# A graph convolution and an LSTM in one kernel: spans of 417 steps in place of 313, other PSUM banks for the gather, kept sums in halves, stores in pairs

## What was changed

The time steps are taken in three windows (417, 417, 416) in place of four, with three live sets of gates (two in sweep 0) in place of four (three). The first sums of sweep 5 are kept gate pair by gate pair. The products `agg1` take PSUM banks in another order, and the own term of block f is computed after the gather of block f+1. Three of the ten output tiles are summed with x by TensorE and copied by ScalarE. Output tiles are stored two at a time, and the queue waits for them after it has read the flag.

```diff
-        WIN = 313
-        WINS = [(0, 313), (313, 313), (626, 312), (938, 312)]
+        WIN = 417
+        WINS = [(0, 417), (417, 417), (834, 416)]
...
-        LIVE = 4
-        FIRST_LIVE = 3
+        LIVE = 3
+        FIRST_LIVE = 2
...
-        later = itertools.cycle(range(BANKS))
+        later = itertools.cycle([2, *held[:3], 1, 0, held[3], spare])
         for product in all_of("agg1", K * B) + all_of("y2", T) + [("size", 1)]:
             put(product, next(later))
...
+        SUMMED_BY_PE = (5, 7, 9)
+        OWN = 4 * ((KEEP * U + Q) % 2)
...
-            for t in range(T):
-                wait_emptied(sp, "out", t)
+            for t in range(0, T, 2):
+                for m in range(t, t + 2):
+                    wait_emptied(sp, "out", m)
                 for a, b in ROWS_SPLIT:
-                    sp.dma_start(out_v[a:b, t, :], out_rows[a:b, t, :]).then_inc(stored, 16)
-            sp.wait_ge(stored, 16 * T * len(ROWS_SPLIT))
+                    sp.dma_start(out_v[a:b, t:t + 2, :], out_rows[a:b, t:t + 2, :]).then_inc(stored, 16)
             sp.wait_ge(flag_ready, 1)
...
+            sp.wait_ge(stored, 16 * T // 2 * len(ROWS_SPLIT))
...
+            def own_columns(f):
+
                 pe.wait_ge(h0_scaled, K)
                 pe.wait_ge(folded21, K)
                 for k in range(K):
...
                 for f in range(K):
                     gather_columns(2, f, 1)
+                    if f > 0:
+                        own_columns(f - 1)
+            own_columns(K - 1)
...
-                for late in range(2):
-                    pe.wait_ge(oper_ready, min(KEEP * U, KEEP * U + i + 1 - Q * (2 - late)))
-                    for q in range(4):
-                        for part in range(2):
-                            for k in range(K - 1, K) if late else range(K - 1):
-                                mm = nc.tensor.matmul(ps[:, half + q, 0:w], w_part[part][:, k, q, j * P:(j + 1) * P],
-                                                      oper[FIRST][:, k, a:a + w], start=(part == 0 and k == 0),
-                                                      stop=(part == 1 and k == K - 1))
-                mm.then_inc(unit_summed if i < Q else first_summed, 1)
...
+                for q in range(4):
+                    if q % 2 == 0:
+                        if i == Q:
+                            pe.wait_ge(z_added, n + 1 - U)
+                        else:
+                            pe.wait_ge(first_kept, 2 * (i - Q) - 1 + q // 2)
+                    for part in range(2):
+                        for k in range(K):
+                            mm = nc.tensor.matmul(ps[:, OWN + q, 0:w], w_part[part][:, k, q, j * P:(j + 1) * P],
+                                                  oper[FIRST][:, k, a:a + w], start=(part == 0 and k == 0),
+                                                  stop=(part == 1 and k == K - 1))
+                    if q % 2:
+                        mm.then_inc(first_summed, 1)
...
-                dve.wait_ge(first_summed, i - Q + 1)
-                nc.vector.scalar_tensor_tensor(out=z, in0=ps[:, 0:4, 0:w], scalar=1.0 / WEIGHT_SCALE, in1=z,
-                                               op0=ALU.mult, op1=ALU.add).then_inc(first_kept, 1)
+                for m in range(2):
+                    dve.wait_ge(first_summed, 2 * (i - Q) + m + 1)
+                    nc.vector.scalar_tensor_tensor(out=z[:, 2 * m:2 * m + 2, :], in0=ps[:, OWN + 2 * m:OWN + 2 * m + 2, 0:w],
+                                                   scalar=1.0 / WEIGHT_SCALE, in1=z[:, 2 * m:2 * m + 2, :],
+                                                   op0=ALU.mult, op1=ALU.add).then_inc(first_kept, 1)
...
+                if t in SUMMED_BY_PE:
+                    wait_bank(pe, "out", t)
+                    pe.wait_ge(x_back, 16 * len(ROWS_SPLIT))
+                    nc.tensor.matmul(bank("out", t)[0:R, :], ident[0:R, 0:R], xr[:, t, :], start=True, stop=False)
```

More of the change, by code:

```diff
@@ L234, in gnn_lstm_kernel @@
         tc = sb("tc", [P, K])
-        change = sb("change", [P, 3, U])
+        change = sb("change", [P, 3, 4 * K])
         worst = sb("worst", [P, 3])
@@ L561, in _ @@
                     sp.dma_start(out_v[:, t, :], xr[:, t, :]).then_inc(stored, 16)
-                sp.wait_ge(stored, 16 * T * (len(ROWS_SPLIT) + 1))
+                sp.wait_ge(stored, 16 * T // 2 * len(ROWS_SPLIT) + 16 * T)
+            sp.wait_ge(stored, 16 * T // 2 * len(ROWS_SPLIT))
         @block.gpsimd
@@ L872, in first_products @@
                 j, a, w = span_of(i)
-                half = 4 * (n % 2) if i < Q else 0
-                if i <= Q:
+                if i < Q:
                     pe.wait_ge(z_added, n + 1 - U)
[L876 to L879, removed]
-                for late in range(2):
-                    pe.wait_ge(oper_ready, min(KEEP * U, KEEP * U + i + 1 - Q * (2 - late)))
-                    for q in range(4):
-                        for part in range(2):
-                            for k in range(K - 1, K) if late else range(K - 1):
-                                mm = nc.tensor.matmul(ps[:, half + q, 0:w], w_part[part][:, k, q, j * P:(j + 1) * P],
-                                                      oper[FIRST][:, k, a:a + w], start=(part == 0 and k == 0),
-                                                      stop=(part == 1 and k == K - 1))
@@ L888, in first_products @@
-                mm.then_inc(unit_summed if i < Q else first_summed, 1)
+                    if is_laid(n - 2):
+                        pe.wait_ge(unit_gated, 2 * n - 3)
+                    for late in range(2):
+                        pe.wait_ge(oper_ready, KEEP * U + i + 1 - Q * (2 - late))
+                        for q in range(4):
+                            for part in range(2):
+                                for k in range(K - 1, K) if late else range(K - 1):
+                                    mm = nc.tensor.matmul(ps[:, 4 * (n % 2) + q, 0:w],
+                                                          w_part[part][:, k, q, j * P:(j + 1) * P],
+                                                          oper[FIRST][:, k, a:a + w], start=(part == 0 and k == 0),
+                                                          stop=(part == 1 and k == K - 1))
@@ new lines, in first_products @@
+                    mm.then_inc(unit_summed, 1)
+                    return
+                for q in range(4):
+                    if q % 2 == 0:
[3 more added lines that the diff above has]
+                            pe.wait_ge(first_kept, 2 * (i - Q) - 1 + q // 2)
+                    for part in range(2):
+                        for k in range(K):
+                            mm = nc.tensor.matmul(ps[:, OWN + q, 0:w], w_part[part][:, k, q, j * P:(j + 1) * P],
+                                                  oper[FIRST][:, k, a:a + w], start=(part == 0 and k == 0),
+                                                  stop=(part == 1 and k == K - 1))
+                    if q % 2:
+                        mm.then_inc(first_summed, 1)
@@ L897, in second_products @@
                     for k in range(j):
-                        mm = nc.tensor.matmul(ps[:, 4 + q, 0:w], w_part[0][:, k, q, j * P:(j + 1) * P],
+                        mm = nc.tensor.matmul(ps[:, 4 - OWN + q, 0:w], w_part[0][:, k, q, j * P:(j + 1) * P],
                                               oper[SECOND][:, k, a:a + w], start=(k == 0), stop=(k == j - 1))
@@ L918, in unit @@
                 done = s * U + i % Q + 1 if sw.frozen else n + 1
-                pe.wait_ge(z_added, n + 1 - U)
+                pe.wait_ge(z_added, n + 1 - U + (n == (KEEP + 1) * U))
                 if is_laid(n - 2) and not laid_by_act(n):
@@ L948, in _ @@
             all_sweeps(pe, unit, (0,), {KEEP: lambda: pe.wait_ge(started, 3), LAST: lambda: pe.wait_ge(ident_ready, 1)})
-            pe.wait_ge(z_added, LAST * U + 2)
-            pe.wait_ge(unit_gated, 2 * len(SWEEPS) * U)
             for t in range(T):
+                if t == 0:
+                    pe.wait_ge(z_added, LAST * U + 1)
+                    pe.wait_ge(unit_gated, 2 * len(SWEEPS) * U - 2)
+                elif t == BANKS // 2:
+                    pe.wait_ge(z_added, LAST * U + 2)
+                    pe.wait_ge(unit_gated, 2 * len(SWEEPS) * U)
+                if t in SUMMED_BY_PE:
+                    wait_bank(pe, "out", t)
+                    pe.wait_ge(x_back, 16 * len(ROWS_SPLIT))
+                    nc.tensor.matmul(bank("out", t)[0:R, :], ident[0:R, 0:R], xr[:, t, :], start=True, stop=False)
                 pe.wait_ge(hidden_ready, (LAST - KEEP) * U + Q * (K - 1) + 1
                            + sum((t + 1) * R > a for a, _ in WINS[1:]))
-                tile_to_rows("out", t, hT)
+                if t in SUMMED_BY_PE:
+                    for k in range(K):
+                        mm = nc.tensor.matmul(bank("out", t)[0:R, k * P:(k + 1) * P], hT[:, k, t * R:(t + 1) * R],
```

(32 more changed lines are left out.)

## What the kernel has to compute

```python
def _gcn2_layer(h, h0, src, dst, norm, w1, w2, b, layer):
    x = h * norm
    agg = jax.ops.segment_sum(x[src], dst, num_segments=h.shape[0])
    agg = agg * norm
    f = agg * (1.0 - ALPHA)
    f0 = h0 * ALPHA
    rst = (1.0 - beta) * f + beta * (f @ w1) + (1.0 - beta) * f0 + beta * (f0 @ w2) + b
    return jax.nn.relu(rst)
...
def step(carry, x_t):
    h_prev, c_prev = carry
    combined = jnp.concatenate((x_t, h_prev), axis=1)
    f_t = jax.nn.sigmoid(combined @ W_f + b_f)
    i_t = jax.nn.sigmoid(combined @ W_i + b_i)
    c_tilde = jnp.tanh(combined @ W_c + b_c)
    c_t = f_t * c_prev + i_t * c_tilde
    o_t = jax.nn.sigmoid(combined @ W_o + b_o)
    h_t = o_t * jnp.tanh(c_t)
...
x = x + _L0_gnn_ref(_layernorm(x, axis=-1), src, dst, ...)
x = x + _L0_ffn_ref(_layernorm(x, axis=-1)[None], ...)[0]
```

## Baseline

| what | before |
|---|---|
| median of 3 runs | 876.4 us (875.7 to 877.35) |
| profiled execution, its own time | 873.65 us |
| its span | 871.9 us |
| TensorE (PE) busy | 815.1 us, 93% of the span |
| VectorE (DVE) busy | 563.2 us, 65% |
| ScalarE (ACT) busy | 456.3 us, 52% |
| GpSimd (POOL) busy | 248.4 us, 28% |
| mean granted TensorE clock | 0.983 of full speed |
| chain that ended last, by engine | PE 88%, DVE 6%, ACT 3%, issue 2% |
| sigmoids of a unit, ACT L1146 | 985 ns each |
| a GpSimd product of a unit, POOL L612 | 758 ns each |

### Its profile

How to read it: one execution, slowest core, us unless ns; L and a number is a source line. 1 busy time by engine, 2 the same in 40 slices (tenths; PEclk the granted TensorE clock), 3 DMA queues, 4 the chain that set the end, 5 groups by cost and what they waited for, 6 DMA issues and landing times.

```text
span 871.9 us, 13334 instructions
## 1 busy us (share of the span) xinstructions
PE 815.1 (93%) x4126; PEld 471.2 (54%) x4126; DVE 563.2 (65%) x1051; ACT 456.3 (52%) x938; POOL 248.4 (28%) x410
## 2 busy tenths in 40 slices
PE   4789999799999999999999999999998899999994
PEld 1344534355544444445545576666676566666673
DVE  5976766493012644523323189999984667999996
ACT  7733533411012300136565289999973234888893
POOL 3332310000000000002112066666652222666552
PEclk9899989999999999999999999999999999999997
DMA  9000001000000340111111087000000000000003
GB/s 283 36 1 1 0 1 61 2 1 1 1 0 0 106 136 25 36 36 37 48 48 37 0 353 236 2 1 2 2 1 1 2 1 1 1 1 1 2 2 118
DMA packets 18734, 35.37 MB, mean 41 GB/s; under 512 B 1428, under 2 KB 9808, under 8 KB 18291
## 3 DMA queue, kind: packets, MB, share of 16 engines
q1 hardware_dynamic: 18671, 34.55, 12.1%
HBM read 19.18 MB, written 15.36 MB: 40 GB/s over the span
## 4 chain that ended last, share of the span: by engine, by line
PE 88%; DVE 6%; ACT 3%; issue 2%; DMA 0%; SPq 0%; DVEq 0%; POOL 0%; POOLq 0%
PE ps L938 27%; PE ps L865 15%; PE ps L659 8%; PE ps L885 8%; PE ps L784 5%; PE ps L806 5%; PE ps L680 4%; PE ps L716 4%; PE ps L815 4%; PE ps L791 4%; DVE arena L1449 2%; DVE arena L1294 1%; PE ps L934 1%; DVE arena L1293 1%; ACT arena L1010 1%
## 5 line engine op out<-in xcount | busy, mean ns | idle before, releaser
L612 POOL TENSOR_TENSOR arena<-arena 128x313 f32<-128x313 f32 (+1 forms) x144 | 109.1, 758 | 511.6 <-ACT arena L1148 424.9
L938 PE MATMUL ps<-arena 128*128 128x313 f16 (+1 forms) x1792 | 248.8, 296 | 2.7 <-ACT ps L1167 1.8
L938 PEld LDWEIGHTS ps<-arena 128*128 128x128 f16 x1792 | 166.9, 97 | 84.3 <-ACT ps L1167 19.0
L1146 ACT ACTIVATE arena<-arena 128x939 f32<-128x939 f32 (+1 forms) x144 | 141.8, 985 | 94.1 <-DVE arena L1465 50.7
L1492 DVE TENSOR_TENSOR_SCAN arena<-arena 128x313 f32<-128x313 f32 (+1 forms) x144 | 149.3, 1037 | 7.4 <-POOL arena L612 7.1
L1478 DVE SCALAR_TENSOR_TENSOR arena<-ps,arena 128x936 f32<-128x936 f32 (+3 forms) x116 | 133.7, 1153 | 12.7 <-PE ps L885 7.8
L865 PE MATMUL ps<-arena 128*128 128x512 f32 (+1 forms) x384 | 134.6, 512 | 0.0
L865 PEld LDWEIGHTS ps<-arena 128*128 128x128 f32 x384 | 72.3, 189 | 61.3 <-issue 61.1
L1293 DVE TENSOR_SCALAR arena<-arena 125x500 bf16<-125x500 int16 x208 | 72.8, 350 | 26.9 <-PE ps L716 24.6
L885 PE MATMUL ps<-arena 128*128 128x313 f16 (+1 forms) x512 | 70.3, 296 | 7.6 <-DVE arena L1449 7.6
L659 PE MATMUL ps<-arena 128*125 128x512 f32 x160 | 72.2, 608 | 1.7 <-ACT arena L1028 1.3
(11 more groups left out here) (181 smaller groups left out, 834.7 us busy)
## 6 DMA issues: line engine op xcount, KB each, us to landing
zx_kept<-arena SPq DMA_DIRECT2D x1, 10000.0 KB, 27.2
arena<-in_L_gnn_w SPq DMA_DIRECT2D x4, 1024.0 KB, 12.2
arena<-in_x SPq DMA_DIRECT2D x5, 448.0 KB
x_kept<-arena SPq DMA_DIRECT2D x10, 224.0 KB
arena<-x_kept SPq DMA_DIRECT2D x1, 2240.0 KB
out<-arena SPq DMA_DIRECT2D x10, 224.0 KB
arena<-in_L_ffn_W_f SPq DMA_DIRECT2D x8, 256.0 KB, 2.8
arena<-in_L_ffn_W_i SPq DMA_DIRECT2D x8, 256.0 KB, 3.0
```

The lines of the kernel that those rows point to most:

```text
L612: nc.gpsimd.tensor_tensor(g[:, 1, :], g[:, 1, :], g[:, 3, :], ALU.mult).then_inc(ig_ready, 1)
L938: mm = nc.tensor.matmul(ps[:, 4 * (n % 2) + q, 0:w], w_part[part][:, k, q, j * P:(j + 1) * P], oper[sw.source][:, k, a:a + w], start=(part ...
L1146: nc.scalar.activation(g[:, 0:3, :], z[:, 0:3, :], ACT.Sigmoid).then_inc(unit_gated, 1)
```

## Timing with the edit

New time over old: 1.0146, so slower.

The changed kernel takes 888.29 us (median of 4 runs, 887.3 to 889.92) against 876.05 us: 12 us slower. The ratio is 1.0146, 95% interval 1.0115 to 1.0176. The profiled execution has a span of 888.2 us at a mean granted clock of 0.984; before it was 871.9 us at 0.983.

What follows compares the result with a forecast made beforehand. The prediction took TensorE and VectorE as both nearly full in the recurrent sweeps, with three windows closing a loop through VectorE's operand write. Savings of 17 us against 21 and 1 us added gave 881 us, range 871 to 889.

Steps and rivals of the forecast that it cites:

- The loop closes and costs 4.0 us a unit, 21 us in all: Sweeps 6 and 7: at Q=3 late products wait on VectorE's operand write; 96 us against 75 us.
- Sweeps 1 to 4 stay level within 2 us: Sweeps 1 to 4, operand written one turn earlier on GpSimd: 48 units of about 2.88 us against 64 of 2.15.
- The rest of the change gives 17 us back: Gather banks 5 us, halved first sums nearly all of 7.6, sweep 5's products, paired stores and fewer additions 4 to 5.
- Sweep 5 and the ending keep their gains with three windows: Sweep 5's kept sums save nearly all of 7.6 us; its wider products, paired stores and fewer late additions 4 to 5.
- Wider first units cost 1 us: Turning from the products of x into the sweeps, with wider first units, costs about 1 us more.
- The strongest other way, a pace of 3.1 us if the loop does not bind: Sweeps 6 and 7 run at VectorE's pace, the 21 us vanish, about 860 us; chance of faster 0.22.
- The sum, 5 us slower: Whole kernel: -17 + 21 + 1, about 5 us slower, 881 us; chance of slower 0.68.

## Review

### Why the prediction was right, and where its sizes were off

The main cause: with three windows of time steps, TensorE's late products of a unit need the operand of the unit three back, and VectorE writes that operand only behind the sum of the unit one back and the scan of the unit two back. The sum cannot start until TensorE has ended that unit one back. This makes one loop per unit: 1.4 us to the scan, 1.0 to the operand write, 0.6 for it, and 1.0 to the next sum. Units of sweeps 6 and 7 took 3.96 us, where TensorE has 2.84 us of products and VectorE was busy for 2.9 us (69.7 us over 24 units). Those sweeps grew from 77.2 to 100.9 us. Of their growth 20 us are this loop, and the rest is mostly a wait of 2.0 us at their start and a stretch at half the granted clock behind it, which cost about 1.7 us. With four windows of 313 put back and all else as changed, the kernel took 860.7 us and the two sweeps 77.2 us; with three windows kept and only the scan moved behind the operand write, a unit took 3.2 us, the two sweeps 83.2 us and the kernel 869.5 us.

Point by point, for the forecast of 881 us (871 to 889) and slower; measured 888.3 us:

- *The loop closes and costs 4.0 us a unit, 21 us in all.* Right in its path and its length: 3.96 us a unit, 24 x 3.96 = 95 us against the 96 forecast; against the 75 us of before that is 20 us. That it came so near is in part luck, as two terms were off by 0.2 us in opposite directions. The scan step took 1.0 us, not the 1.2 scaled from the kernel before, where the scan runs beside a product of GpSimd and takes longer. The four late products with the handoffs between the two engines took 1.05 us (0.90 and 0.15), not 0.8 to 0.9. The two sweeps grew by 23.7 us, and the other 3.6 us, at their start, were not in the forecast: TensorE first waits 2.0 us for the last sum of sweep 5, because the second products of that sweep end in the banks that sweep 6 begins with, and then runs 3.4 us at a granted clock of 0.50, which costs about 1.7 us.
- *Sweeps 1 to 4 stay level within 2 us.* Right: 138.5 to 137.4 us. There GpSimd writes the operand one turn earlier, and TensorE stays the limit.
- *The rest of the change gives 17 us back.* The step that was mis-sized. With the windows put back it was 14 us, by stages 3.6 us ahead of the sweeps, where 5 had been taken for the gather, 9.4 us in sweep 5 (92.1 to 82.7), and 1.3 us in the last sweep and ending. With three windows only 9.4 us came back in all: 3.6 ahead of the sweeps, 1.1 in sweeps 1 to 4 and 6.3 in sweep 5, less the 1.6 by which the ending grew.
- *Sweep 5 and the ending keep their gains with three windows.* That was taken for granted and failed. In sweep 5 the last second products must wait 3.6 us for the operand three units back, in the same way as above, where with four windows the wait there is 1.6 us. Behind it they run at a granted clock of 0.50, which costs another 1.7 us; with four windows the clock stays at 1.00 there. So the gain was 6.3 us and not 9.4. The last sweep and the ending became 1.6 us longer than before; with four windows they were 1.3 us shorter. From the end of the last sum to the last hidden state it takes 5.6 us with units of 416 and took 4.5 us with 312, and the first units of the last sweep still wait for the loop. That the fewer additions behind it do not make up for this is argued from the stage as a whole, not shown by a run of its own.
- *Wider first units cost 1 us.* They cost nothing that can be seen: the stage ahead of the sweeps takes 333.4 us with three windows and with four.
- *The strongest other way, a pace of 3.1 us if the loop does not bind.* It was not what happened, but it told the ceiling rightly: with the scan out of the loop the pace was 3.2 us. Even so three windows were slower than four, 869.5 against 860.7 us.
- *The sum, 5 us slower.* By stages it came to 14 us, and to 12 us in the medians. The 5 us of the forecast become 14 with 7.6 us less given back, 2.7 us more in sweeps 6 and 7 and no 1 us for the first units. The measured time lies 0.7 us inside the upper end of the range, so the mechanism was right and the size was not.

The Trainium skill, "Perfetto Trace Analysis", section "Optimization Strategy", says that a gap which repeats on the engine that should be full can mean that SBUF or PSUM ran out. Here a gap of 1 us repeats on both engines, and the number of live gate sets is not its cause: with four windows and three live sets the pace was 2.34 to 2.40 us against 2.34. The Trainium skill, "Perfetto Trace Analysis", section "Matmuls", says that larger products are more efficient when possible. The trace agrees, but the gain is small: 134 ns for 312 or 313 columns and 177 ns (2.84 us for 16) for 416 or 417. Sweeps 1 to 4, which treat the same columns in both kernels, became 1.1 us or 0.8% shorter, little beside what the loop took.

### What to carry to other kernels

When work is cut into fewer, larger pieces, count for each dependency how many pieces lie between writer and reader, and how many turns late each in-order engine does its part; a distance of Q pieces with an engine that runs two turns behind leaves Q-3 pieces of slack here, and at Q=3 the stages stop overlapping although no engine is full. Read it from the profile as two engines that each wait for the other once a unit. If the large pieces are wanted, move off the loop what it doesn't need (here the scan, worth 18 us in sweeps 6 and 7), but only where there is a loop: with a unit to spare the same order was slower by 0.8% here. Look at the granted clock behind each new long wait and not at its mean: here two waits of 3.6 and 2.0 us were each followed by 3.4 us at half clock, which added 1.7 us each. And time the parts of a combined change apart: all but the windows of this one was worth 14 us, and the windows took 28 us.

### What the runs showed of the hardware that was not expected

VectorE's scan and a product of GpSimd slow each other, and it is the one that starts second that takes longer. In sweep 6 of the changed kernel the 416-step scan at 770.97 runs while GpSimd stands still, 1.07 us; at 562 us, in the sweeps whose operand GpSimd writes, the two overlap for 0.40 us (start us, us):

```profile
561.44 0.92 POOL L637 TENSOR_TENSOR arena<-arena 128x416 f16<-128x416 f32 x1
...
561.96 1.28 DVE L1533 TENSOR_TENSOR_SCAN arena<-arena 128x417 f32<-128x417 f32 x1
```

Nearly all scans of sweeps 1 to 4 took 1.27 to 1.32 us, those of sweeps 6 and 7 took 1.02 to 1.08. The sum, which reads PSUM and one tensor of SBUF, takes 1.46 us in both stretches. So the loop of sweeps 6 and 7, with its gaps, ran faster scans than the full stretches did.

The kernel before, in its two orders, shows the turn. As it was, a GpSimd product runs when the scan starts, and in sweep 6 most scans of 312 or 313 steps take 0.98 to 1.00 us, the next GpSimd product 0.79. With the operand write ahead of the scan, the scan starts first, and GpSimd's product beside it is the longer one:

```profile
760.84 0.86 DVE L1492 TENSOR_TENSOR_SCAN arena<-arena 128x312 f32<-128x312 f32 x1
761.21 1.02 POOL L612 TENSOR_TENSOR arena<-arena 128x312 f32<-128x312 f32 x1 [0.81 <-ACT arena L1146]
```

The Trainium skill, "SBUF — State Buffer", section "Who interferes with whom", says that a VectorE instruction with two SBUF inputs and a GpSimd instruction that reads SBUF contend for a shared pair of SBUF ports, and that the one that comes second is blocked. These numbers agree in direction and in which of the two grows, but not in size: in the changed kernel the scan grew by 0.21 us beside an overlap of 0.40 us. No run here took GpSimd's work away from beside the scan, so that the ports are the cause was not tested by itself.
